# Four conditioned FFN layers on one core: routing's small products placed behind the down products of their unit, and the last group's routing dealt over other passes of layer 3

## The chip, the cores and the metric

The kernel runs on one core of a Trainium2 chip. The metric is the device time in microseconds of one execution; three runs of the kernel before gave a median of 786.41 us (785.91 to 787.48).

## What is computed

A tensor x of 64 batches, 32 channels and 512 features goes through four residual layers, x = x + ffn(cond(x)). Layer 0 is a grouped convolution and a mixture of 28 low-rank experts; layer 1 a linear layer with fake quantisation; layer 2 a gated FFN of width 1792; layer 3 a mixture of three experts of which two are used, chosen for a batch row by the first token of that row. Layers 1 to 3 first mix the channels by a matrix made from the condition vector. The part that the change touches, cut:

```python
def _L2_ffn_ref(x, W_gate, W_up, W_down):
    gate = jnp.einsum('bsh,mh->bsm', x, W_gate)
    up = jnp.einsum('bsh,mh->bsm', x, W_up)
    h = jax.nn.silu(gate) * up
    return jnp.einsum('bsm,hm->bsh', h, W_down)

def _L3_ffn_ref(h, gate_w, gate_b, w1, b1, w2, b2):
    ...
    modality_ratio = text_strength / (vision_strength + 1e-08)
    router_input = jnp.concatenate([h, modality_ratio], axis=-1)
    gate_scores = jax.nn.softmax(router_input @ gate_w + gate_b, axis=-1)
    top_val, top_idx = jax.lax.top_k(gate_scores, TOP_K)
    top_val = top_val / (jnp.sum(top_val, axis=-1, keepdims=True) + 1e-08)
    expert_out = _expert_outputs(h, w1, b1, w2, b2)      # tanh, gelu, silu experts
    ...
        j = top_idx[:, 0, i]
        moe_out = moe_out + top_val[..., i:i + 1] * expert_out[j, batch_idx]
```

## The kernel before

The 64 x 32 rows are cut into 16 tiles of 128 rows (four batches each) and, in layers 2 and 3, into four groups of four tiles. Every engine has its own program, written out by hand in the order in which it runs; semaphores tie them together, so the order of the code is the order of the work on each engine.

**Layer 2** runs groups s = 0 to 3 of 14 units m each. On TensorE (PE) a unit is 16 matmuls of gate and up (line 2004), then small work of the routing of the group before (s - 1), and then `down2(s, m - 2)` (line 1861), the eight matmuls of the down product two units back. ScalarE (ACT) takes the silu and the upper half of the hidden rows (`hh`, line 1052); VectorE (DVE) multiplies (line 1505), makes the lower half (`hl`, line 1507), and does its part of the routing after `hl` of the unit. The routing of a group, by units: `cond3` 2 to 5 on PE, `logits` 3 to 6 on DVE (three products with an accumulated sum, line 1356, and a sum of absolute values, line 1359), `router_sums` 7 on PE (line 1888) and `shares` and `others` on DVE, `class_rows` 8 on PE (line 1898) and `route_two` on DVE with the exponential on ACT (`route_exp`, line 1024), `classes` 9 on DVE. In the last group (s = 3) the rows of the first three groups are also put in order of their experts: `ranks(0)` in unit 10 on PE, `order_one(0)` on DVE, `permutation(0)` in unit 11 on PE (line 1920), `indices(0)` on DVE.

**Layer 3** goes over 16 tiles of rows in that order, in 34 passes p: tiles 0 to 13 hold rows that lack one expert each and take two passes, A (even p) and B (odd p); the last two tiles take three. A pass on PE is `pre3(p)` (line 1955), in an odd pass the transposes of the next tile (line 1932), `hidden3_t(p - 1)` (line 1966), and `down3(p - 2)` (line 1987). On DVE it is `b1_add` (line 1544), the lower halves (lines 1530 and 1550), `activated` (lines 1569 to 1576), and in an odd pass from 3 on `tile_out` (line 1592). After `indices(0)` the first ten tiles can be gathered; the routing of the last group, which is needed for tiles 10 to 15 alone, runs during passes 2 to 16 behind the pass's own work on each engine: `cond3(3, .)` in passes 2 to 5 on PE; on DVE `logits` in 3 to 10, `shares` 11, `others` 12, `route_two`, `classes` and `remaining` 13, `order_one(1)` 14, `order_two` 15, `indices(1)` 16; on PE `router_sums` 11, `class_rows` 13, `ranks(1)` 14, `left_ranks` 15, `permutation(1)` 16; on ACT `route_exp` 12. At the start of an A pass DVE reads two numbers of the tile's choice from memory into registers (`value_load`, line 1598).

GpSimd (POOL) splits late weights during the last group of layer 2, then issues `gather_t(0)` (line 756) and the other gathers; in layer 3 it does per tile: `scatter(t)` after `tile_out(t)`, the gathers of later tiles, and `bias_rows(t + 2)`, three times a scaling and an addition (lines 780 and 782), which DVE's `tile_out(t + 2)` needs. The queue of SP stores the last group's rows and then, after `route_two` has written its table, that table.

The order in a unit of layer 2 and in a pass of layer 3, on PE:

```python
                    if s == LAST and m == 11:
                        permutation(0)
                    if m >= LAG2:
                        down2(s, m - LAG2, s == 0)
...
                if p >= 2:
                    down3(p - 2, at2[p - 2])
                if p == 11:
                    router_sums(LAST)
```

Of the kernel before, what the change touches and what calls it, by code (L numbers as in the profile page):

```python
# [29 lines left out]
GT = 4  # L30
# [56 lines left out]
def build(nc, x_rows, x_taps, cond_t, fside, cw_t, conv_w, l0_w, l0_ga, l0_lb,  # L87
          mlp_w01, mlp_w2, mlp_b01, mlp_b2, mix_w, mix_b, l1_w, l1_b,
          wg, wu, wd, gate_w, gate_w_last, gate_b, w1, b1, w2, b2, out):
    with ExitStack() as ctx:  # L90
# [726 lines left out]
        def _(act):  # L817
# [281 lines left out]
            for p, (t, kind) in enumerate(PASSES):  # L1099
                if p + 1 == FIRST_PASS[t + 1] and t + 1 < SLOTS:  # L1100
                    tokens_hi(t + 1)
                if p >= 1:
                    hidden3_hi(p - 1)
                functions(p)
                if p == 0:
                    x3_last_hi(0)
                if 2 <= p < 2 + GT:
                    rows_out(LAST, p - 2)
                if 2 <= p < 1 + GT:
                    x3_last_hi(p - 1)  # L1110
                if p == 12:
                    route_exp(LAST)
# [14 lines left out]
        def _(dve):  # L1127
# [211 lines left out]
            def col(n, w=GT):  # L1339
                return rt[:, n:n + w]  # L1340
# [7 lines left out]
            def logits(c, k, experts=range(E3)):  # L1348
# [9 lines left out]
                if E3 - 1 in experts:  # L1358
                    v.tensor_reduce(rt[:, ABS + j:ABS + j + 1], tf[:, j], AX.X, ALU.add, apply_absolute_value=True).then_inc(s_lg, 1)

            def shares(c):

# [11 lines left out]

            def others(c):

# [8 lines left out]
                                rt[:, TMP + 36:TMP + 44].rearrange("p (q j) -> p q j", q=2),  # L1385
                                col(TMP + 28).unsqueeze(1).to_broadcast([P, 2, GT]), ALU.subtract).then_inc(s_dd, 1)

                a0, b0, c0 = (col(LL + 12 + GT * e) for e in range(E3))
# [50 lines left out]
            def remaining():  # L1439

                dve.wait_ge(s_clsd, GROUPS)
                route.link(v.tensor_scalar(few(NT, 1), few(TK0, 1), -1.0, 1.0, ALU.mult, ALU.add))
                v.tensor_scalar(clb[:], cls[:], few(NT, 1), 1.0, ALU.mult, ALU.mult).then_inc(s_clsd, 1)
# [54 lines left out]
            for s in range(GROUPS):  # L1498
                c = s - 1
                for m in range(MT):  # L1500
# [9 lines left out]
                    if s >= 1 and m == 7:  # L1510
                        shares(c)
                        others(c)
                    if s >= 1 and m == 8:
# [81 lines left out]
            for p, (t, kind) in enumerate(PASSES):  # L1595
# [16 lines left out]
                if 2 <= p < 1 + GT:  # L1612
                    x3_lo(p - 1)
                if 3 <= p < 3 + 2 * GT:
                    logits(LAST, (p - 3) // 2, ((0, 1), (2,))[(p - 3) % 2])
                if p == 11:
                    shares(LAST)
                if p == 12:
                    others(LAST)
                if p == 13:  # L1620
                    route_two(LAST)
                if p == 13:
                    classes(LAST)
                    remaining()
                if p == 14:
                    order_one(1)
                if p == 15:
                    order_two()
                if p == 16:
                    indices(1)  # L1630
# [5 lines left out]
        def _(pe):  # L1636
# [353 lines left out]
            for s in range(GROUPS):  # L1990
# [3 lines left out]
                for m in range(MT):  # L1994
# [16 lines left out]
                    if s >= 1 and 2 <= m < 6:  # L2011
                        cond3(c, m - 2)
                    if s >= 1 and m == 7:
                        router_sums(c)
# [4 lines left out]
                    if s == LAST and m == 11:  # L2019
                        permutation(0)  # L2020
                    if m >= LAG2:
                        down2(s, m - LAG2, s == 0)
                if s < LAST:
# [8 lines left out]
            for p, (t, kind) in enumerate(PASSES):  # L2032
# [17 lines left out]
                if p >= 2:  # L2050
                    down3(p - 2, at2[p - 2])
                if p == 11:
                    router_sums(LAST)
                if p == 13:
                    class_rows(LAST)
                if p == 14:
                    ranks(1)
                if p == 15:
                    left_ranks()
                if p == 16:  # L2060
                    permutation(1)
# [83 lines left out]
```

## Time and profile before

| | us |
|---|---|
| median of three runs | 786.41 (785.91 to 787.48) |
| the profiled execution | 786.86 |
| its span, first to last instruction | 785.1 |
| PE busy | 750.6 (96% of the span) |
| PE weight loads busy | 609.0 (78%) |
| DVE busy | 478.0 (61%) |
| ACT busy | 276.0 (35%) |
| POOL busy | 419.8 (53%) |
| layer 2, last group, unit 0 to 13 | 460.38 to 549.34 |
| layer 3, pass 0 to the end | 549.34 to 785.1 |

The span is measured from the first to the last instruction of one profiled execution; 1.76 us of that execution lie outside it. Matmuls are pipelined, so a busy PE can also be a PE at half its clock; the granted clock of a stretch (column PEclk, 1.00 is 2.4 GHz and 0.50 is 1.2 GHz) tells that. The rows read are in a section below.

### The profile page before, as it was taken

What the parts mean: (1) busy time and instruction counts of PE and PEld (TensorE: products, weight loads), DVE (VectorE), ACT (ScalarE), POOL (GpSimd) and SP (SyncE); (2) the same over time, 40 slices, a digit from 0 to 9 for tenths busy, and PEclk for the clock granted to TensorE, in tenths of its full rate; (3) what the DMA queues carried; (4) which work ended last, traced back from release to release, by engine and by line L of the source; (5) the groups of instructions that cost most, each with busy time, mean ns of one, the idle gap of its engine ahead of it and who ended that gap; (6) DMA issues with size and microseconds to landing.
All of it is one profiled execution on the core that took longest, in us unless ns stands there. A gap on an engine that the chain in (4) does not pass through costs nothing.

```text
span 785.1 us, 11128 instructions
## 1 busy us (share of the span) xinstructions
PE 750.6 (96%) x3616; PEld 609.0 (78%) x3631; DVE 478.0 (61%) x1038; ACT 276.0 (35%) x532; POOL 419.8 (53%) x449
## 2 busy tenths in 40 slices
PE   4999999999899999999999999899899988999997
PEld 3588878777688888888788888777688766888886
DVE  2556777668522255753477256874688888576633
ACT  6344445444432233242334243232342332233211
POOL 2476667775435532110411045778567866778871
PEclk9799999999999999999999999998999988999999
DMA  9346556644052013110330022324313211212110
GB/s 278 67 94 168 161 162 188 176 135 135 14 178 77 28 42 106 55 28 0 94 108 21 8 80 81 121 63 131 117 42 108 69 41 48 76 42 82 57 39 27
DMA packets 49335, 69.60 MB, mean 89 GB/s; under 512 B 25864, under 2 KB 26120, under 8 KB 49016
## 3 DMA queue, kind: packets, MB, share of 16 engines
q1 hardware_dynamic: 39520, 38.65, 16.5%
q0 software_dynamic: 9152, 29.69, 12.0%
q8 instruction: 31, 0.51, 0.3%
q10 hardware_dynamic: 608, 0.55, 0.2%
q14 instruction: 24, 0.20, 0.1%
HBM read 45.71 MB, written 17.66 MB: 81 GB/s over the span
## 4 chain that ended last, share of the span: by engine, by line
PE 74%; DVE 16%; issue 4%; ACT 3%; DVEq 1%; POOL 1%; DMA 1%; SPq 0%; ACTq 0%; POOLq 0%
PE bank L2004 23%; PE bank L1861 11%; PE bank L1702 8%; PE bank L1955 7%; PE bank L1987 7%; PE bank L1647 5%; PE bank L1740 3%; DVE junk L1356 2%; PE bank L1831 2%; PE bank L1772 1%; PE bank L1752 1%; PE bank L1966 1%; DVE sil L1544 1%; PE bank L1881 1%; DVE f L1575 1%
## 5 line engine op out<-in xcount | busy, mean ns | idle before, releaser
L1505 DVE TENSOR_TENSOR sil<-bank,sil 128x512 f32<-128x512 f32 x56 | 38.6, 690 | 99.5 <-PE bank L2004 99.5
L1955 PE MATMUL bank<-wda,xch 128*128 (+1 forms) x272 | 88.6, 408 | 3.9 <-DVE xcl L1530 3.9
L2004 PE MATMUL bank<-th,wgr 128*128 128x512 f32 x224 | 89.4, 399 | 2.3 <-POOL tl L563 1.8
L1861 PE MATMUL bank<-wda,hh 128*128 128x512 f32 x224 | 89.3, 399 | 0.0
L1861 PE MATMUL bank<-wda,hl 128*128 128x512 f32 x224 | 88.2, 394 | 0.0
L2004 PE MATMUL bank<-tl,wgr 128*128 128x512 f32 x224 | 88.2, 394 | 0.0
L2004 PE MATMUL bank<-th,wur 128*128 128x512 f32 x224 | 87.9, 392 | 0.0
L2004 PE MATMUL bank<-tl,wur 128*128 128x512 f32 x224 | 87.5, 391 | 0.0
L1052 ACT ACTIVATE hh<-sil 128x512 fp32r<-128x512 f32 x56 | 35.4, 632 | 110.1 <-DVE sil L1505 110.1
L782 POOL TENSOR_TENSOR raw<-raw,bias 128x512 f32<-128x512 f32 x48 | 67.1, 1397 | 4.0
L1044 ACT ACTIVATE sil<-bank 128x512 f32<-128x512 f32 x56 | 33.4, 597 | 100.2 <-PE bank L2004 100.2
L1507 DVE TENSOR_TENSOR hl<-sil,hh 128x512 fp32r<-128x512 f32 x56 | 44.5, 794 | 39.1 <-ACT hh L1052 39.1
L1955 PEld LDWEIGHTS bank<-wda,xch 128*128 128x128 f32 x272 | 53.1, 197 | 15.5 <-issue 4.3
L1987 PE MATMUL bank<-wgr,hth 128*128 (+1 forms) x136 | 56.1, 412 | 0.0
L1544 DVE TENSOR_TENSOR sil<-bank,b1c 128x512 f32<-128x512 f32 x34 | 23.4, 689 | 52.1 <-PE bank L1955 42.7
L1955 PE MATMUL bank<-wda,xcl 128*128 (+1 forms) x136 | 55.1, 405 | 0.0
L2004 PEld LDWEIGHTS bank<-th,wgr 128*128 128x128 f32 x224 | 42.7, 191 | 14.7 <-DVE tl L1312 2.4
L563 POOL TENSOR_TENSOR tl<-tf,th 128x512 fp32r<-128x512 f32 x8 | 12.0, 1519 | 78.1 <-ACT th L949 78.1
L1987 PE MATMUL bank<-wgr,htl 128*128 (+1 forms) x136 | 53.3, 392 | 0.0
L1987 PE MATMUL bank<-wur,hth 128*128 (+1 forms) x136 | 53.0, 390 | 0.0
L1084 ACT ACTIVATE hth<-bank 128x512 fp32r<-128x512 f32 x34 | 20.3, 597 | 84.0 <-PE bank L1966 83.9
L2004 PEld LDWEIGHTS bank<-th,wur 128*128 128x128 f32 x224 | 42.4, 189 | 9.1
(326 smaller groups left out, 1879.4 us busy)
## 6 DMA issues: line engine op xcount, KB each, us to landing
tap<-in_x_taps_dram SPq DMA_DIRECT2D x16, 260.0 KB, 2.8
xin<-in_x_rows_dram SPq DMA_DIRECT2D x16, 256.0 KB, 3.0
xd<-xo SPq DMA_DIRECT2D x16, 256.0 KB, 3.2
xc<-xd SPq DMA_DIRECT2D x16, 256.0 KB, 3.3
xres<-xd SPq DMA_DIRECT2D x4, 1024.0 KB, 5.6
xd<-xres SPq DMA_DIRECT2D x4, 1024.0 KB, 4.6
tsd<-tf SPq DMA_DIRECT2D x4, 1024.0 KB, 4.3
raw<-in_w_dram POOLq DMA_DIRECT2D x16, 256.0 KB, 3.1
```

The lines of the kernel that those rows point to most:

```text
L782: nc.gpsimd.tensor_tensor(xgb[:, t % 2], xgb[:, t % 2], tmpb[:], ALU.add).then_inc(ch_xb, 1)
L1044: nc.scalar.activation(sil[:, m % 2], p_pre[2 * m % 3][:], ACT.Silu).then_inc(s_sil, 1)
L1052: nc.scalar.activation(hh[:, m % HSLOTS], hf[:, m % 2], ACT.Copy).then_inc(s_hh, 1)
L1505: v.tensor_tensor(hf[:, m % 2], p_pre[(2 * m + 1) % 3][:], sil[:, m % 2], ALU.mult).then_inc(s_hf, 1)
L1507: v.tensor_tensor(hl[:, m % HSLOTS], hf[:, m % 2], hh[:, m % HSLOTS].bitcast(F32), ALU.subtract).then_inc(s_hl, 1)
L1544: v.tensor_tensor(s1[:, p % 2], bank[(p + 1) % 2][:], b1c[:, bass.ds(at, D)] if kind in "AB" else b1c[:, at:at + D], ALU.add).then_inc(s_s ...
L1647: last = mm(p_cv[:].rearrange("p (b n) -> p b n", b=BPT), w, x, start=(n == 0), stop=(n == 3 * SHIFTS - 1))
L1702: last = mm(dst, x[:, k], w[:, k, :], start=(n == 0), stop=(stop and n == 3 * PH - 1), skip_group_check=True)
L1861: last = mm(p_acc[j][:], h[:, m % HSLOTS, j * P:(j + 1) * P], wda[:, m * D:(m + 1) * D], start=(m == 0 and n == 0), stop=(m == MT - 1 and ...
L1955: last = mm(bank[(p + 1) % 2][:], x, y, start=(k == 0 and n == 0), stop=(k == KT - 1 and n == 2))
L1987: last = mm(out_, x, y, start=(begins and k == 0 and n == 0), stop=(ends and k == FT - 1 and n == 2))
L2004: last = mm(p_pre[(2 * m + b) % 3][:], w[:, (m * KT + kt) * P:(m * KT + kt + 1) * P], x[:, kt], start=(kt == 0 and n == 0), stop=(kt == KT ...
```

## The change

It moves instructions and adds or drops none (PE, DVE and ACT keep 3706, 993 and 468 rows of program).

In layer 2, on PE, `down2(s, m - 2)` now stands right behind the gate and up products of its unit (and behind `cond3`), ahead of `router_sums`, `class_rows`, `ranks(0)` and `permutation(0)`.

In layer 3, the last group's `logits` go in passes 3 to 8 instead of 3 to 10 (2, 3, 3, 2, 3, 3 instructions instead of two in each of eight passes); `others` is cut into `differences` (what the exponential needs) and `others` (the rest); and the steps stand at these passes:

| step | engine | before | now |
|---|---|---|---|
| `router_sums` | PE | 11 | 9 |
| `shares` | DVE | 11 | 9 |
| `differences` | DVE | 12 | 10 |
| `others` | DVE | 12 | 11 |
| `route_exp` | ACT | 12 | 11 |
| `class_rows` | PE | 13 | 12 |
| `classes`, `remaining` | DVE | 13 | 12 |
| `ranks(1)` | PE | 14 | 13 |
| `order_one(1)` | DVE | 14 | 13 |
| `left_ranks` | PE | 15 | 14 |
| `order_two` | DVE | 15 | 14 |
| `route_two` | DVE | 13 | 14, behind `order_two` |
| `permutation(1)` | PE | 16 | 15 |
| `indices(1)` | DVE | 16 | 15 |

```diff
@@ ScalarE, layer 3
-                if p == 12:
+                if p == 11:
                     route_exp(LAST)
@@ VectorE
+            LATE_LOGITS = {3: ((0, (0, 1)),), 4: ((0, (2,)), (1, (0,))), 5: ((1, (1, 2)),), 6: ((2, (0, 1)),),
+                           7: ((2, (2,)), (3, (0,))), 8: ((3, (1, 2)),)}
...
-            def others(c):
+            def differences(c):
...
                                 col(TMP + 28).unsqueeze(1).to_broadcast([P, 2, GT]), ALU.subtract).then_inc(s_dd, 1)
+
+            def others():
...
                         shares(c)
-                        others(c)
+                        differences(c)
+                        others()
...
-                if 3 <= p < 3 + 2 * GT:
-                    logits(LAST, (p - 3) // 2, ((0, 1), (2,))[(p - 3) % 2])
+                for k, experts in LATE_LOGITS.get(p, ()):
+                    logits(LAST, k, experts)
+                if p == 9:
+                    shares(LAST)
+                if p == 10:
+                    differences(LAST)
                 if p == 11:
-                    shares(LAST)
+                    others()
                 if p == 12:
-                    others(LAST)
-                if p == 13:
-                    route_two(LAST)
-                if p == 13:
                     classes(LAST)
                     remaining()
+                if p == 13:
+                    order_one(1)
                 if p == 14:
-                    order_one(1)
+                    order_two()
+                    route_two(LAST)
                 if p == 15:
-                    order_two()
-                if p == 16:
                     indices(1)
@@ TensorE, layer 2
                     if s >= 1 and 2 <= m < 6:
                         cond3(c, m - 2)
+                    if m >= LAG2:
+                        down2(s, m - LAG2, s == 0)
                     if s >= 1 and m == 7:
                         router_sums(c)
...
                     if s == LAST and m == 11:
                         permutation(0)
-                    if m >= LAG2:
-                        down2(s, m - LAG2, s == 0)
@@ TensorE, layer 3
-                if p == 11:
+                if p == 9:
                     router_sums(LAST)
+                if p == 12:
+                    class_rows(LAST)
                 if p == 13:
-                    class_rows(LAST)
+                    ranks(1)
                 if p == 14:
-                    ranks(1)
+                    left_ranks()
                 if p == 15:
-                    left_ranks()
-                if p == 16:
                     permutation(1)
```

On PE in unit 11 of the last group of layer 2, around `permutation(0)`, before (line 2004 is the up product, 1920 to 1923 the permutation, 1861 the down product):

```order
L2004 MATMUL bank<-th,wur 128x512
L2004 MATMUL bank<-tl,wur 128x512
L1920 MATMUL bank<-hot,bval 128x40
L1922 MATMUL bank<-hot,cls 1x10
L1923 MATMUL bank<-hot,cls 1x10
L1861 MATMUL bank<-wda,hh 128x512
L1861 MATMUL bank<-wda,hl 128x512
```

and now (the same lines are 2011, 1927 to 1930 and 1868):

```order
L1868 MATMUL bank<-wda,hh 128x512
L1868 MATMUL bank<-wda,hl 128x512
L1927 MATMUL bank<-hot,bval 128x40
L1929 MATMUL bank<-hot,cls 1x10
L1930 MATMUL bank<-hot,cls 1x10
L2011 MATMUL bank<-th,wgr 128x512
```

The eight down products (the last two stand here) moved from behind the permutation to ahead of it.

On DVE in layer 3, before, at the end of `activated` and of `differences`' part in pass 12 (lines 1378 to 1384 are that part, 1391 and after the rest of `others`):

```order
L1382 TENSOR_TENSOR rt<-rt 128x4
L1383 TENSOR_TENSOR rt<-rt 128x4
L1384 TENSOR_TENSOR rt<-rt 128x8
L1391 TENSOR_TENSOR rt<-rt 128x4
L1392 TENSOR_TENSOR rt<-rt 128x4
L1393 TENSOR_TENSOR rt<-rt 128x4
L1394 TENSOR_SCALAR rt<-rt 128x12
L1396 TENSOR_TENSOR rt<-rt 128x4 x3
L1398 TENSOR_TENSOR rt<-rt 128x4 x3
L1400 TENSOR_TENSOR rt<-rt 128x12
```

and now, from the end of `differences` in pass 10 to the start of `others` in pass 11 (1550 is `b1_add`, 1598 `tile_out`, 1396 the first line of `others`):

```order
L1386 TENSOR_TENSOR rt<-rt 128x4
L1387 TENSOR_TENSOR rt<-rt 128x8
L1550 REGISTER_ALU
L1550 ISA
L1550 TENSOR_TENSOR sil<-bank,b1c 128x512
L1536 TENSOR_TENSOR xcl<-bank,xch 128x512
L1556 TENSOR_TENSOR htl<-bank,hth 128x512
L1579 SCALAR_TENSOR_TENSOR f<-f,sil 128x512
L1581 TENSOR_SCALAR f<-f,xgg 128x512
L1582 SCALAR_TENSOR_TENSOR hw<-f,xgg 128x512
L1598 TENSOR_TENSOR ob<-bank,raw 128x512
L1396 TENSOR_TENSOR rt<-rt 128x4
```

A whole B pass with its `tile_out` now stands between the two parts, and `others` follows a `tile_out` instead of the end of an A pass.

On ACT in layer 3, before, from pass 11 to pass 13 (1024 is `route_exp`, 1093 the tanh, 1095 the gelu):

```order
L1084 ACTIVATE hth<-bank 128x512
L1093 ACTIVATE f<-sil 128x512
L1095 ACTIVATE f<-sil 128x512
L1024 ACT_TABLE_LOAD
L1024 ACTIVATE rt<-rt 128x8
L1077 ACTIVATE xch<-bank 128x512
L1084 ACTIVATE hth<-bank 128x512
L1093 ACTIVATE f<-sil 128x512
L1095 ACT_TABLE_LOAD
L1095 ACTIVATE f<-sil 128x512
```

and now:

```order
L1084 ACTIVATE hth<-bank 128x512
L1093 ACTIVATE f<-sil 128x512
L1095 ACTIVATE f<-sil 128x512
L1024 ACT_TABLE_LOAD
L1024 ACTIVATE rt<-rt 128x8
L1084 ACTIVATE hth<-bank 128x512
L1093 ACTIVATE f<-sil 128x512
L1095 ACT_TABLE_LOAD
L1095 ACTIVATE f<-sil 128x512
```

The exponential with its table load moved one pass up, and the load that brings the gelu's table back moved from the gelu of a B pass (13) to that of an A pass (12).

## Rows read from the trace of the kernel before

**Rows 1.** The page, part 4: the chain that ended last, shares by engine

```profile
PE 74%; DVE 16%; issue 4%; ACT 3%; DVEq 1%; POOL 1%; DMA 1%; SPq 0%; ACTq 0%; POOLq 0%
```

**Rows 2.** Windows, layer 2: span, then PE, PEld, DVE, ACT, POOL busy, PEclk, DMA, GB/s

```profile
498.22:506.75 8.53, 6.41 (x31) 5.10 (x30) 6.92 (x15) 1.86 (x3) 7.39 (x10) 1.00 0.23 69
...
524.69:535.10 10.41, 8.14 (x32) 6.25 (x31) 9.29 (x24) 1.23 (x2) 8.85 (x12) 0.78 0.24 76
535.10:541.59 6.49, 6.49 (x25) 5.25 (x24) 1.28 (x3) 1.23 (x2) 5.68 (x7) 0.83 0.30 81
```

**Rows 3.** The chain in a unit without waits: start us, us, what

```profile
438.46 1.81 PE bank L1861 x8
440.27 3.63 PE bank L2004 x16
```

**Rows 4.** Timeline of PE, last group: start us, us, idle before and its releaser

```profile
504.13 0.39 PE L1888 MATMUL bank<-rt,mvis 128*128 128x4 f32 x2 [2.12 <-DVE rt L1359]
...
530.76 0.65 PE L1920 MATMUL bank<-hot,bval 64*128 64x40 f32 x2 [2.27 <-DVE hot L1466]
...
547.04 0.60 PE L1932 MATMUL bank<-ident,xc 128*128 128x128 f32 x4
```

**Rows 5.** Timeline of DVE, last group of layer 2

```profile
510.50 0.17 DVE L1401 TENSOR_SCALAR rt<-rt 128x12 f32<-128x12 f32 x1
...
522.50 0.69 DVE L1505 TENSOR_TENSOR sil<-bank,sil 128x512 f32<-128x512 f32 x1 [1.64 <-PE bank L2004]
...
529.37 1.33 DVE L1466 TENSOR_SCALAR hot<-iota,srt 64x40 f32<-64x40 f32 x1
```

**Rows 6.** Source view of the token gathers, line 756: issue to landing

```profile
DMA to landing us min/median/max: 3.3/3.5/5.2
```

**Rows 7.** Timeline of POOL: the first gather, and one bias addition of layer 3

```profile
536.95 1.06 POOL L756 DMA_INDIRECT xc<-tsd,idx  x1 [0.16 <-issue]
...
637.67 1.29 POOL L782 TENSOR_TENSOR raw<-raw,bias 128x512 f32<-128x512 f32 x1
```

**Rows 8.** Windows of passes 13, 16, 18 and 19 of layer 3

```profile
634.09:645.09 11.00, 7.52 (x41) 6.08 (x40) 10.44 (x26) 4.35 (x8) 8.09 (x9) 0.91 0.16 50
...
662.69:670.91 8.22, 8.22 (x34) 6.36 (x34) 5.43 (x12) 1.75 (x4) 3.58 (x4) 0.79 0.19 65
...
677.41:683.34 5.93, 5.93 (x29) 4.90 (x28) 4.18 (x7) 1.64 (x3) 3.84 (x5) 1.00 0.41 132
683.34:689.68 6.34, 6.34 (x33) 5.34 (x32) 3.03 (x5) 2.13 (x4) 5.94 (x6) 1.00 0.15 45
```

**Rows 9.** DVE by lines, 592.04 to 662.2 us: busy, mean ns, idle before

```profile
L1544 DVE TENSOR_TENSOR sil<-bank,b1c 128x512 f32<-128x512 f32 x10 | 6.9, 686 | 7.6 <-issue 7.5
```

**Rows 10.** Windows around single routing pieces of DVE: span, busy of each engine

```profile
509.19:510.67 1.48, 1.35 (x6) 0.77 (x5) 1.34 (x14) 1.45 (x2) 0.00 (x0) 1.00 0.00 0
639.68:643.51 3.83, 0.91 (x5) 0.41 (x3) 3.69 (x13) 1.18 (x3) 3.33 (x4) 0.95 0.00 0
655.46:661.02 5.56, 4.99 (x26) 3.85 (x25) 5.28 (x16) 1.09 (x2) 5.18 (x5) 1.00 0.02 3
512.58:518.73 6.15, 6.15 (x29) 5.09 (x28) 5.91 (x16) 1.78 (x2) 5.63 (x6) 1.00 0.16 45
648.74:650.76 2.02, 2.02 (x10) 1.64 (x9) 1.78 (x16) 0.00 (x0) 1.35 (x2) 0.70 0.03 10
671.02:672.45 1.43, 1.43 (x7) 1.17 (x8) 1.36 (x5) 0.00 (x0) 1.32 (x2) 1.00 0.00 0
```

**Rows 11.** Timeline of DVE in layer 3

```profile
637.72 1.25 DVE L1381 TENSOR_TENSOR rt<-rt 128x4 f32<-128x4 f32 x1
...
646.95 0.49 DVE L1575 TENSOR_SCALAR f<-f,xgg 128x512 f32<-128x512 f32 x1 [0.84 <-ACT f L1095]
...
667.43 0.69 DVE L1544 TENSOR_TENSOR sil<-bank,b1c 128x512 f32<-128x512 f32 x1 [1.48 <-PE bank L1955]
```

**Rows 12.** Timeline of ACT: the reload after the exponential

```profile
644.99 1.28 ACT L1095 ACT_TABLE_LOAD   x1
```

## Prediction

> **What bounds the kernel now.** I read the chain of waits first: PE has 74% of it and DVE 16% [rows 1], so an edit pays where DVE ends a wait of PE, and two stretches have such waits. The first is the last group of layer 2. A unit without waits takes 3.63 us of gate and up and 1.81 us of down, 5.44 us in all [rows 3]; unit 7 takes 8.53, unit 11 10.41 and unit 12 6.49 [rows 2]. The timeline of PE says why: `router_sums` waits 2.12 us for DVE, `permutation` waits 2.27 us for DVE's `hot` [rows 4], and around the second wait the granted clock falls to 0.78 and 0.83, a mix of the 1.2 and 2.4 GHz levels [rows 2]. Around the first wait it stays at 1.00 [rows 2], so a wait of two us does not always bring it down.
>
> The second stretch is passes 6 to 17 of layer 3. Once the routing is over, an A pass takes 5.93 us and a B pass 6.34, a pair 12.27; pass 13 takes 11.00 and pass 16 8.22 [rows 8]. Who sets that? From 592.04 to 662.2 us the idle time ahead of DVE's ten `b1_add` is 7.6 us, nearly all of it `issue`, that is the register loads of five tiles and not PE [rows 9]. DVE has no other wait there but 0.84 us for a gelu [rows 11]. DVE works without a pause, so PE's wait in pass 13 is a consequence: to take it away alone gives nothing, and layer 3 becomes shorter only as far as DVE's own work does. Only at pass 16 does DVE wait for PE, 1.48 us [rows 11], when PE runs at a clock of 0.79 [rows 8].
>
> **The change, part by part.** *Layer 2, down product first.* No instruction is added; 1.81 us of work now stands ahead of each small product, and the product's readers get it up to 1.81 us later.
>
> Unit 7: of the wait of 2.12 the down product fills 1.81, so unit 8 starts 1.81 earlier. Unit 8: `class_rows` needs DVE's line 1401, which ends at 510.50 + 0.17 = 510.67 [rows 5] whatever PE does, and with the down product already done behind it unit 9 also starts about 1.8 earlier. Unit 10: DVE's product of that unit had itself waited 1.64 us for PE [rows 5]; PE is now early enough, so DVE's chain moves up by 1.64, and `hot`, which ended at 529.37 + 1.33 = 530.70 [rows 5], ends at 529.06. Unit 11 starts at 524.69 - 1.84 = 522.85, is through its down product at 528.29, and waits 0.8 instead of 2.27 us. With 0.75 for the permutation, unit 12 starts at 529.85 instead of 535.10. So short a wait should leave the clock up, as the longer one in unit 7 did; then unit 12 takes 5.44 instead of 6.49, and unit 13 starts 5.25 + 1.05 = **6.3 us earlier**. If the clock falls all the same, 10.41 + 6.49 - 2 x 5.44 - 2.27 - 0.75 = 3.0 of this is not had, and 3.3 are left.
>
> What is late next is the first token gather. POOL issues it at 536.95 when its weight splits are done, not when the indices are [rows 7]; gathers land 3.3 to 5.2 us after issue, 3.5 at the median [rows 6], that is at 540.25 to 542.15. PE's first transposes move from 547.04 [rows 4] to 540.74. At the median nothing is lost, at the worst 1.4. I take 0. The readers of the small products (`shares`, `classes`, `order_one`, each queued on DVE behind the lower half of its unit) are hidden by that half: for `order_one(0)`, `ranks` is done at about 522.6 and the lower half only at 525.34 - 1.64 = 523.7. In the groups s = 1 and 2 I cost the move at nothing, since DVE is ahead of PE there; without that cover it is 1.81 each.
>
> *Layer 3.* The sum is made on DVE, over what it has to do up to the end of pass 15, when it has caught up. Where POOL works matters: an operation of 128x4 elements takes 1.25 us when an addition of POOL (1.29) runs beside it [rows 11, 7]. The pieces and the same or near pieces without POOL [rows 10]:
> - Rest of `others`, from behind an A pass to behind a `tile_out`, after which POOL only issues DMAs: 3.83 with POOL, 1.48 without. Bounds 0 and -2.3; I take **-2.3**, since `route_two` took 2.02 in just that place.
> - `order_one(1)`, also from an A to a B pass: 5.56 now. `route_two` with as many instructions takes 2.02 in a B pass, but has shorter chains. Bounds 0 and -3.5; I take 3.0 us for it, **-2.5**.
> - `route_two`, from a B to an A pass: 2.02 now, 6.15 beside POOL in layer 2. Bounds 0 and +4.1; I take the middle, **+2.0**. Behind it SP stores its table a pass later; the gathers that read it are those of tiles 10 and up, issued from pass 17 on: nothing.
> - `indices(1)` comes into the stretch, where pass 16 had room for it: bounds 0 and +1.4; I take **+1.4** [rows 10].
> - The gelu's table load of 1.28 [rows 12] now falls in an A pass, where DVE has less to do before it needs the gelu. Before, it cost 0.84 [rows 11]. Bounds 0 and +0.4; **+0.4**.
> - `logits`: the same 16 operations, but four passes get a third. Each third one can meet POOL for up to 1.25 [rows 11]. Bounds 0 and +5.0; I take one in four or so, **+1.0**.
>
> The sum on DVE is 0.0. The Trainium skill, SBUF — State Buffer, section "SBUF: two separate sides", says that VectorE and GpSimd share a pair of ports as an exclusive lock, and that the loser is blocked for the whole of the other's instruction. The 1.25 beside 1.29 us agrees; taken strictly, the rule speaks against the third logits and against `route_two` in an A pass, which is my first rival.
>
> `class_rows` now waits for `others` one DVE piece of 1.5 us and a `tile_out` behind the pass's `activated`, under the transposes and `down3` of PE, so its wait should go; as said, this alone gives nothing. What is had is the tail: pass 16 took 8.22 against 5.93, 2.3 more, of which some is the permutation (it moves to pass 15, where PE waits for DVE anyway) and the rest the low clock. Bounds 0 and -2.3; without the long wait of pass 13 I take **-1.5**.
>
> Sum: -6.3 + 0.0 - 1.5 = -7.8. The profiled execution took 786.86 us, its span 785.1 and 1.76 around it, and lies 0.45 above the median of 786.41. 786.86 - 7.8 = 779.1, and **778.6** against the median.
>
> **The rivals.**
> 1. *POOL blocks DVE.* All four third logits meet an addition: +5.0 instead of +1.0, so 782.6. For it: POOL was busy 5.18 of the 5.56 us of `order_one` [rows 10]. Against: DVE's operations follow each other closely, and POOL can as well be the one that waits.
> 2. *Layer 2 gives half.* The clock falls in unit 11 all the same: 3.0 of the 6.3 are lost, 781.6. For it: it fell with the wait of 2.27. Against: 0.8 is far shorter.
> 3. *Better.* `order_one` takes 2.0 (-1.0), `route_two` stays at 2.0 (-2.0), no logits are blocked (-1.0), the whole tail goes (-0.8): 773.8.
> 4. *Slower: the clock in layer 3.* With more on DVE in passes 4 to 9, PE waits a little in each pass from 6 on, and each pass then runs as pass 16 did, 2.3 over [rows 8]. From the fourth such pass the 7.8 are gone; with six it is 778.6 + 13.8 = 792.4. For it: the low clock stands beside waits for DVE [rows 2, 8]. Against: unit 7 had 2.12 of wait at 1.00, and a slow PE under a busy DVE costs nothing.
> 5. *It does not do what it says.* `ranks` come 1.8 us later by the new order, so `order_one(0)` starts later and PE waits for `hot` as before. It decides once `ranks` is over 1.1 late (523.7 - 522.6). Then layer 2 gives 1.8, layer 3 loses the 1.5 by some blocked operations: about 786.
>
> **How the numbers follow.** Chances: the forecast 0.47, rival 1 0.20, rival 2 0.10, rival 3 0.12, rival 4 0.05, rival 5 0.06. The range of 774.0 to 784.8 takes in the first four with the bounds of their costs partly added (rival 1 with 2 us more on `route_two` is 784.6) and leaves out 4, 5 and the edges. A measurement of this kernel tells 0.2%, 1.6 us, from no change; so faster is below 784.8: 0.47 + 0.20 + 0.10 + 0.12 = 0.89. Within 0.2%: 0.06, rival 5. Slower: 0.05, rival 4.
>
> **What would show it.** Right: unit 7 near 6.7 us, unit 11 near 7, unit 12 at 5.44 and PEclk 1.00 there; no idle PE over 1 us before `permutation(0)`; PE's first token transposes at about 541; pass 16 near 6 us. On DVE: rest of `others` near 1.5, `order_one(1)` near 3. Wrong: PEclk under 0.9 in units 11 and 12; pass pairs of 14 us and more from 4 to 9; `route_two` of 6 us; DVE waiting for `cls` in pass 12; the transposes of tile 0 waiting for their gather.

## The result and the profile after

The changed kernel takes 783.83 us (median of seven runs, 781.76 to 785.65), the kernel before 786.47 (seven runs beside them): ratio 0.9963, interval 0.9945 to 0.9981. So 2.6 us are gained where 7.8 were forecast. The profiled execution is the slowest of the seven, 785.65 (span 783.9), so its trace shows 1.2 us of gain, not 2.6. The new lines push the line numbers: gate and up are now L2011, down L1868, first products of a pass L1962.

The chain of waits, by engine, stands against [rows 1]:

```profile
PE 69%; DVE 13%; issue 6%; POOL 5%; ACT 3%; DMA 2%; DVEq 1%; SPq 0%; POOLq 0%; ACTq 0%
```

PE's share has fallen, `issue` and POOL have grown: the part of the end that PE sets became smaller. Where the rest lies the shares do not say.

**Layer 2 did what was said, in this pair of executions.** Windows of units 7, 11 and 12 in the changed kernel (columns as in [rows 2]) and PE's timeline at the places of [rows 4]:

```profile
498.38:504.94 6.56, 6.30 (x32) 5.01 (x30) 5.61 (x10) 1.35 (x3) 5.74 (x7) 1.00 0.29 86
522.82:529.05 6.23, 6.23 (x33) 4.85 (x31) 5.42 (x16) 1.09 (x2) 5.38 (x8) 1.00 0.29 84
529.05:534.62 5.57, 5.57 (x28) 4.61 (x25) 4.25 (x10) 1.37 (x3) 4.78 (x6) 1.00 0.32 94
```

```profile
504.25 0.39 PE L1895 MATMUL bank<-rt,mvis 128*128 128x4 f32 x2 [0.26 <-DVE rt L1359]
...
528.52 0.41 PE L1927 MATMUL bank<-hot,bval 64*128 64x40 f32 x2
...
540.69 0.66 PE L1939 MATMUL bank<-ident,xc 128*128 128x128 f32 x4 [0.47 <-DMA xc<-tsd,idx]
```

The wait before `router_sums` is 0.26 instead of 2.12, `permutation` has no wait at all instead of 2.27, the clock is 1.00 in all three units, and the first token transposes wait 0.47 for their gather at 540.69 (541 was said). Pass 0 starts at 543.04 instead of 549.34, 6.30 earlier (6.45 from the start of the group, which is 0.15 later here).

**Layer 3 gave it back.** The table is worked out from PE's first product of each pass in the two profiled executions:

| stretch, us | before | after | difference |
|---|---|---|---|
| unit 0 of the last group to pass 0 | 88.96 | 82.51 | -6.45 |
| passes 0 to 2 | 19.52 | 21.44 | +1.92 |
| passes 3 to 9 | 45.46 | 50.52 | **+5.06** |
| passes 10 to 19 | 75.36 | 73.44 | -1.92 |
| passes 20 to 32 | 79.46 | 79.49 | 0.03 |

The loss is in passes 3 to 9, where only the logits (and in pass 9 `router_sums` and `shares`) came in. Windows of these seven passes, of the kernel before and then of the changed one:

```profile
568.86:614.32 45.46, 45.46 (x223) 37.63 (x221) 37.79 (x62) 17.18 (x31) 34.47 (x30) 1.00 0.24 77
```

```profile
564.48:615.00 50.52, 46.97 (x229) 38.06 (x227) 42.70 (x68) 17.19 (x31) 37.03 (x33) 1.00 0.22 69
```

The first column after the span is PE: before, PE was busy for 45.46 of 45.46 us. The prediction looked at DVE from pass 6 on and found no pause; PE had none either. Now PE is idle for 3.55 us of the 50.52; the other 1.5 us of the 5.06 are busy time of PE, `router_sums` among it. The third column is DVE: 42.70 - 37.79 = 4.91 us more work, and the stretch is 5.06 longer. The time in which DVE is not busy stayed (45.46 - 37.79 = 7.67 and 50.52 - 42.70 = 7.82): ahead of `b1_add` (L1544, now L1550) 4.9 and 4.4 us of it are `issue`, the register loads, and 1.2 a wait for PE in pass 3. The added work did not go into it. The granted clock is 1.00 in both.

What DVE's 4.9 us are, by its lines over the same windows (busy us, mean ns), before and after:

```profile
L1356 DVE SCALAR_TENSOR_TENSOR junk<-tf,gwc 128x512 f32<-128x512 f32 x9 | 6.7, 740 | 0.1
L1544 DVE TENSOR_TENSOR sil<-bank,b1c 128x512 f32<-128x512 f32 x7 | 4.8, 686 | 6.2 <-issue 4.9 <-PE bank L1955 1.2
...
L1573 DVE SCALAR_TENSOR_TENSOR f<-f,sil 128x512 f32<-128x512 f32 x4 | 3.0, 741 | 0.0
```

```profile
L1356 DVE SCALAR_TENSOR_TENSOR junk<-tf,gwc 128x512 f32<-128x512 f32 x12 | 11.0, 919 | 0.1
L1550 DVE TENSOR_TENSOR sil<-bank,b1c 128x512 f32<-128x512 f32 x7 | 4.8, 690 | 6.3 <-issue 4.4 <-PE bank L1962 1.2 <-DVE junk L1356 0.6
...
L1579 DVE SCALAR_TENSOR_TENSOR f<-f,sil 128x512 f32<-128x512 f32 x3 | 3.1, 1036 | 0.0
```

Three more logits at 0.74 are 2.2 us, twelve that take 0.18 longer are 2.1, one more reduction 0.69. Of the other operations some grew and some shrank (the product L1573, now L1579, from 741 to 1036 ns, the scaling L1575, now L1581, from 1166 to 627), which comes to about nothing. Pass 7 shows how an operation grows: three operations of 0.68, 0.48 and 0.75 us (their lengths where POOL's arithmetic is cut, e4 below) take 4.3 beside three of POOL, and PE waits. In the kernel before the same three took 3.3 (0.76, 1.51 and 1.07), and PE did not wait.

```profile
598.34 1.74 DVE L1579 SCALAR_TENSOR_TENSOR f<-f,sil 128x512 f32<-128x512 f32 x1
600.01 0.92 DVE L1581 TENSOR_SCALAR f<-f,xgg 128x512 f32<-128x512 f32 x1
600.96 1.63 DVE L1582 SCALAR_TENSOR_TENSOR hw<-f,xgg 128x512 f32<-128x512 f32 x1
```

```profile
598.26 1.28 POOL L782 TENSOR_TENSOR raw<-raw,bias 128x512 f32<-128x512 f32 x1
599.64 1.01 POOL L780 TENSOR_SCALAR bias<-b2c,xgg 128x512 f32<-128x512 f32 x1
600.73 1.32 POOL L782 TENSOR_TENSOR raw<-raw,bias 128x512 f32<-128x512 f32 x1
```

```profile
602.65 0.66 PE L1973 MATMUL bank<-ident,hw 128*128 128x128 f32 x4 [1.50 <-DVE hw L1582]
```

The other pieces, in the windows that answer to [rows 10] (rest of `others`, `order_one`, `route_two`, `indices`), and pass 16, which answers to [rows 8]:

```profile
632.65:634.19 1.54, 1.54 (x11) 1.26 (x10) 1.40 (x13) 0.60 (x1) 1.07 (x1) 1.00 0.00 0
646.87:648.85 1.98, 1.98 (x12) 1.64 (x11) 1.70 (x15) 0.60 (x1) 1.31 (x2) 1.00 0.00 0
654.82:659.70 4.88, 3.31 (x19) 2.41 (x17) 4.64 (x16) 0.77 (x2) 3.81 (x4) 1.00 0.00 0
663.78:664.56 0.78, 0.78 (x3) 0.65 (x2) 0.71 (x6) 0.00 (x0) 0.41 (x1) 0.50 0.00 0
...
661.04:669.81 8.77, 8.77 (x29) 6.98 (x30) 5.94 (x14) 2.06 (x4) 3.83 (x4) 0.67 0.21 61
```

```profile
661.04 1.22 PE L1962 MATMUL bank<-wda,xch 128*128 x2 [2.91 <-DVE xcl L1536]
```

The first and second fell as far as said or further, and `indices` costs 0.78 where 1.4 was said; `route_two` rose from 2.02 to 4.88. DVE comes out of it late, PE waits 2.91 us for `xcl` at the start of pass 16 and runs that pass at a clock of 0.67.

### The profile page after: what moved, and what is told of

Read it like the earlier page. It is cut to its first block, busy times and chain, and to the rows that moved or that the text cites. A ratio compares the mean times of both kernels' runs of the same rounds, so it can differ in the third digit from the quotient of the medians.

```text
span 783.9 us, 11128 instructions
## 1 busy us (share of the span) xinstructions
PE 747.6 (95%) x3616; PEld 603.8 (77%) x3631; DVE 479.5 (61%) x1038; ACT 275.9 (35%) x532; POOL 417.5 (53%) x449
## 4 chain that ended last, share of the span: by engine, by line
PE 69%; DVE 13%; issue 6%; POOL 5%; ACT 3%; DMA 2%; DVEq 1%; SPq 0%; POOLq 0%; ACTq 0%
PE bank L2011 20%; PE bank L1868 9%; PE bank L1709 8%; PE bank L1962 8%; PE bank L1994 7%; PE bank L1654 4%; PE bank L1747 3%; PE bank L1838 2%; POOL wur L662 2%; PE bank L1779 1%; PE bank L1759 1%; DMA tap<-in_x_taps_dram 1%; DVE junk L1356 1%; PE bank L1973 1%; DVE tl L1312 1%
## 5 line engine op out<-in xcount | busy, mean ns | idle before, releaser
L1962 PE MATMUL bank<-wda,xch 128*128 (+1 forms) x272 | 88.3, 407 | 8.4 <-DVE xcl L1536 5.7
L2011 PE MATMUL bank<-th,wgr 128*128 128x512 f32 x224 | 89.1, 398 | 2.4 <-POOL tl L563 1.8
L1868 PE MATMUL bank<-wda,hh 128*128 128x512 f32 x224 | 87.5, 391 | 0.0
L2011 PE MATMUL bank<-th,wur 128*128 128x512 f32 x224 | 87.4, 390 | 0.0
L2011 PE MATMUL bank<-tl,wgr 128*128 128x512 f32 x224 | 87.3, 390 | 0.0
L1868 PE MATMUL bank<-wda,hl 128*128 128x512 f32 x224 | 87.2, 389 | 0.0
L2011 PE MATMUL bank<-tl,wur 128*128 128x512 f32 x224 | 87.2, 389 | 0.0
L1962 PEld LDWEIGHTS bank<-wda,xch 128*128 128x128 f32 x272 | 52.6, 196 | 20.5 <-issue 9.6
L1550 DVE TENSOR_TENSOR sil<-bank,b1c 128x512 f32<-128x512 f32 x34 | 23.5, 691 | 55.1 <-PE bank L1962 35.0
L1962 PE MATMUL bank<-wda,xcl 128*128 (+1 forms) x136 | 55.0, 405 | 0.0
L2011 PEld LDWEIGHTS bank<-th,wgr 128*128 128x128 f32 x224 | 42.0, 188 | 14.4 <-DVE tl L1312 2.6
L2011 PEld LDWEIGHTS bank<-th,wur 128*128 128x128 f32 x224 | 42.1, 188 | 8.9
```

Of the source, the lines that this page charges most:

```text
L1868: last = mm(p_acc[j][:], h[:, m % HSLOTS, j * P:(j + 1) * P], wda[:, m * D:(m + 1) * D], start=(m == 0 and n == 0), stop=(m == MT - 1 and ...
L1962: last = mm(bank[(p + 1) % 2][:], x, y, start=(k == 0 and n == 0), stop=(k == KT - 1 and n == 2))
L2011: last = mm(p_pre[(2 * m + b) % 3][:], w[:, (m * KT + kt) * P:(m * KT + kt + 1) * P], x[:, kt], start=(kt == 0 and n == 0), stop=(kt == KT ...
```

## The experiments

All twelve were timed beside the kernel before, four kernels on one chip at a time; its medians there were 786.37, 786.49 and 785.64. Ratios are to the kernel before; 0.001 is 0.79 us. The theory after the traces: layer 2 gives its 6.3 us; in layer 3 POOL's arithmetic on the bias rows lengthens DVE's operations, and the new dealing costs what it does by that. The rival: nothing in layer 3 costs by itself, the early start is what is lost there.

**e1, the layer 2 part alone.**

```
 (kernel before)
+                    if m >= LAG2:
+                        down2(s, m - LAG2, s == 0)
                     if s >= 1 and m == 7:
                         router_sums(c)
...
-                    if m >= LAG2:
-                        down2(s, m - LAG2, s == 0)
```

> The kernel before with nothing but the down product moved ahead of the small products of its unit. Theory (layer 2 gives its 6.3 us, 1.9 of them are lost again in passes 1 and 2, and the other moves in layer 3 cost about 3 on DVE): 6.3 - 1.9 = 4.4 us under the kernel before, ratio 0.9944, faster than the whole change. My prediction's own terms: 6.3 us, 0.992. Rival (the early start itself is lost in layer 3, whatever is done there): 2.6 us as with the whole change, 0.9967.

781.79 us, ratio 0.9938 (0.9914 to 0.9961): 4.9 us, near the theory, and by the medians 2.0 us under the whole change; the intervals of the two ratios overlap.

**e2, the layer 3 part alone.**

```
 (changed kernel)
-                    if m >= LAG2:
-                        down2(s, m - LAG2, s == 0)
                     if s >= 1 and m == 7:
 ...
                         permutation(0)
+                    if m >= LAG2:
+                        down2(s, m - LAG2, s == 0)
```

> The kernel before with nothing but the routing of the last group dealt over other passes of layer 3. Theory: DVE works without a pause from pass 4 to 15 and now takes 3.0 us longer there, so about 3 us slower, ratio 1.004. My prediction's terms: 0.0 on DVE and -1.5 in the tail, 0.998. Rival (the early start is what is lost): no change, 1.000.

789.85 us, ratio 1.0042 (1.0024 to 1.006): 3.3 us slower. The early start is not what is lost; the moves in layer 3 cost by themselves. Its twelve executions spread from 786.51 to 791.70, and the trace is that of the fastest.

**e3 and e4, POOL's arithmetic cut from 512 columns to 8, in the kernel before and in the changed one.** The rest of the second bias is then missing from the output.

```
-tensor_scalar(tmpb[:], b2c[:, e * D:(e + 1) * D], xgg...
-tensor_tensor(xgb[:, t % 2], xgb[:, t % 2], tmpb[:], ALU.add)
+tensor_scalar(tmpb[:, 0:8], b2c[:, e * D:e * D + 8], xgg...
+tensor_tensor(xgb[:, t % 2][:, 0:8], xgb[:, t % 2][:, 0:8], tmpb[:, 0:8], ALU.add)
```

> The kernel before, with the two operations of POOL for each bias row in layer 3 cut from 512 columns to 8 (the rest of the second bias is left out of the output). Theory (POOL's operations block those of DVE, and DVE sets passes 4 to 15): DVE's 85.3 us from b1_add of pass 4 to the end of pass 15 shrink towards PE's own 12.27 us per pair, so 6 to 10 us faster, ratio 0.987 to 0.992. Rival (DVE's own work and the order of its queue set the time, POOL's operations do not): under 2 us faster, above 0.997.

> The changed kernel, with the same cut in POOL's bias rows (the rest of the second bias is left out of the output). Theory: without the blocking the moves in layer 3 cost nothing, so that this kernel is 5 to 8 us under the kernel before with the same cut, 12 to 17 under the kernel before itself, ratio 0.978 to 0.985. Rival (the moves cost what they cost by the order of DVE's queue, not by POOL): again some 2.6 us under the kernel before with the same cut.

e3: 775.51 us, 0.9856 (0.983 to 0.9882), 10.9 us under the kernel before, a little more than expected. e4: 769.85, 0.9787 (0.9761 to 0.9813), so 5.7 us under e3. Without POOL's arithmetic the change is worth twice what it is worth with it. The windows of passes 3 to 9, of e3 and then of e4:

```profile
569.12:614.34 45.22, 45.22 (x223) 37.65 (x222) 33.66 (x63) 16.94 (x31) 19.62 (x30) 1.00 0.25 77
```

```profile
563.79:609.59 45.80, 45.80 (x229) 38.23 (x227) 36.13 (x70) 17.04 (x31) 20.04 (x30) 1.00 0.24 76
```

The added logits are in e4 too (DVE 36.13 against 33.66), and the stretch is only 0.58 longer. So the 5 us need both: work put on DVE, and POOL's arithmetic, beside which DVE has no room for it. A wait for the bias rows is not what e3 gives back: in the kernel before and in the changed one the operation of DVE that reads them, `tile_out`, waits for PE alone (6.2 us in three waits in both). In e4 a logit takes 687 ns, against 919 in the changed kernel, in e2 and in e5:

```profile
L1356 DVE SCALAR_TENSOR_TENSOR junk<-tf,gwc 128x512 f32<-128x512 f32 x12 | 8.2, 687 | 0.1
```

The Trainium skill, SBUF — State Buffer, section "SBUF: two separate sides", has VectorE (in an operation with two SBUF inputs or in a two-port mode) and GpSimd hold a shared pair of ports as an exclusive lock, the loser blocked for the whole of the other's instruction. The lengths agree: 1.74 us for an operation of 0.68 is that and 1.06 more, and the addition of POOL that had started 0.08 us ahead of it took 1.28.

**e5, e1 and the early logits alone**; `LATE_LOGITS` is the change's table.

```
 (e1)
-                if 3 <= p < 3 + 2 * GT:
-                    logits(LAST, (p - 3) // 2, ((0, 1), (2,))[(p - 3) % 2])
+                for k, experts in LATE_LOGITS.get(p, ()):
+                    logits(LAST, k, experts)
```

> The kernel of e1 (down product first) with the logits alone dealt over passes 3 to 8 as in the change; all other routing stays where it was before. Theory: the third logits put into A passes stand beside POOL's additions, and some 1.7 us of blocking come on top of the kernel of e1: 783.5, ratio 0.9963 to the kernel before. My prediction's term for the logits: +1.0, so 782.8. Rival (the loss of layer 3 lies in the pieces after the logits alone): as e1, 781.8, ratio 0.994.

785.54 us, 0.9985 (0.9966 to 1.0004), 3.7 us over e1. Both numbers expected were too small, the theory's 1.7 as well as the prediction's 1.0. The window of passes 3 to 9 in its trace:

```profile
561.97:613.31 51.34, 46.61 (x223) 37.26 (x221) 44.35 (x68) 16.95 (x31) 39.69 (x36) 1.00 0.22 68
```

Its profiled execution took 781.30, the second fastest of twelve, and gets 4.1 us back in passes 10 to 19 (71.29 us against 75.36 in e1); ten of the other eleven, which no trace shows, took 784.66 and more. So that trace shows the loss in passes 3 to 9, and the price in the whole kernel comes from the medians; why two executions got it back stays open.

**e6, another dealing: nearly all pieces in B passes.** PE's small products and the exponential move with them.

```
+LATE_LOGITS = {3: ((0, (0, 1, 2)),), 5: ((1, (0, 1, 2)),), 7: ((2, (0, 1, 2)),), 9: ((3, (0, 1, 2)),)}
 ...
-                if p == 9:
-                    shares(LAST)
-                if p == 10:
-                    differences(LAST)
 ...
+                if p == 11:
+                    shares(LAST)
+                    differences(LAST)
+                    others()
+                if p == 13:
+                    classes(LAST)
+                    remaining()
+                    route_two(LAST)
+                if p == 15:
+                    order_one(1)
+                if p == 16:
+                    order_two()
+                if p == 17:
+                    indices(1)
```

> The changed kernel with another dealing of the last group's routing: whole logits in the B passes 3, 5, 7, 9, shares, differences and the rest in 11, class counts and route_two in 13, order_one in 15, order_two in 16, indices in 17, so that nearly all stands behind a tile_out, when POOL issues DMAs. Theory (what POOL does beside a piece sets its length): passes 4 to 16 take 2 to 4 us less than in e1, so 778 to 780, ratio 0.989 to 0.992. Rival (DVE's own sum of work sets the time, the place of a piece does not matter): as the whole change or e1, 782 to 784, ratio 0.994 to 0.997.

777.51 us, 0.9893 (0.9874 to 0.9912): as the theory had it, by the medians 4.3 us under e1 and 6.3 under the change. Where a piece stands decides.

**e7 and e8, the bias products on ScalarE**, in e1 and in the changed kernel. POOL keeps three additions per tile.

```
+nc.scalar.activation(prod[e], b2c[:, e * D:(e + 1) * D], ACT.Copy, scale=xgg[:, t % 4, g:g + 1])
-nc.gpsimd.tensor_scalar(tmpb[:], b2c[...], xgg[...], 1.0, ALU.mult, ALU.mult)
-nc.gpsimd.tensor_tensor(xgb[:, t % 2], xgb[:, t % 2], tmpb[:], ALU.add)
+nc.gpsimd.tensor_tensor(xgb[:, t % 2], xgb[:, t % 2], prod[e], ALU.add)
```

> The kernel of e1, with the products of the second bias and the gates made by ScalarE (which is idle for two thirds of layer 3), so that POOL has three additions per tile instead of three products and three additions: 4.2 us of POOL's arithmetic in the place of 7.0. The output is whole. Theory (the blocking goes with POOL's busy time): about 40% of the 11 us that e3 gave back, some 4.5 us under e1, so 777, ratio 0.988. Rival (ScalarE becomes late, tanh and gelu stand behind the products): no gain on e1 or a loss, 782 or more, ratio above 0.994.

> The changed kernel, with the products of the second bias made by ScalarE as in e7. Theory: the extra of the change over e1 (2 us) shrinks with the blocking to about 1, so 778, ratio 0.989 to 0.990. Rival (the extra has nothing to do with POOL): still 2 us over e7, 779 or more.

e7: 778.79 us, 0.9906 (0.9881 to 0.9931), 2.5 us under e1, half of what was expected. e8: 780.24, 0.9927 (0.9905 to 0.9948), 1.7 us over e7; between the theory's 1 and the rival's 2 that tells nothing.

**e9, the pieces of the change with the logits as before**, so that every later piece stands two passes later than in the change.

```
-                for k, experts in LATE_LOGITS.get(p, ()):
-                    logits(LAST, k, experts)
-                if p == 9:
+                if 3 <= p < 3 + 2 * GT:
+                    logits(LAST, (p - 3) // 2, ((0, 1), (2,))[(p - 3) % 2])
+                if p == 11:
                     shares(LAST)
-                if p == 10:
+                if p == 12:
                     differences(LAST)
 ...
```

> The changed kernel with the logits dealt as before (16 operations over passes 3 to 10), and all pieces behind them as in the change, two passes later, so each in the same kind of pass (A or B). Theory after e5 (the logits, put closer together beside POOL's additions, are the main cost of the change in layer 3, and the other pieces gain about what the prediction said): 1.7 to 2.9 us under e1, 779 to 780, ratio 0.990 to 0.992. Rival (the pieces behind the logits cost too): e1 or more, 782 to 784, ratio 0.994 to 0.997.

779.21 us, 0.9921 (0.99 to 0.9941), as the theory had it. Passes 3 to 9 take 45.56 us again:

```profile
564.53:610.09 45.56, 45.50 (x222) 37.64 (x221) 37.80 (x62) 17.17 (x31) 36.47 (x32) 1.00 0.24 76
```

With e5 this gives the term its size: the early logits cost 0.0047 or 3.7 us on top of e1, and 0.0042 or 3.3 us when only they and the two passes of delay are between the kernels.

**e10, e6 with the logits as before**; `router_sums`, which needs the last of them, goes from pass 10 to 11.

```
-                for k, experts in LATE_LOGITS.get(p, ()):
-                    logits(LAST, k, experts)
+                if 3 <= p < 3 + 2 * GT:
+                    logits(LAST, (p - 3) // 2, ((0, 1), (2,))[(p - 3) % 2])
```

> The kernel of e6 with the logits dealt as before, in thirds over the passes 3 to 10, so that four single logits stand in A passes. Theory (an operation in an A pass meets POOL): some 1 to 2 us over e6, 778.5 to 779.5, ratio 0.990 to 0.991. Rival (the whole gain of e6 comes from the pieces behind the logits): as e6, 777.5, ratio 0.989 or less.

777.44 us, 0.9882 (0.9862 to 0.9903): the rival. Whole logits in B passes are no better than thirds in all; the gain of e6 is that of the later pieces.

**e11, e6 and the products on ScalarE**: the edits of e6 and of e7 together.

> The kernel of e6 and the products of the second bias on ScalarE, as in e7; the output is whole. Theory: what POOL still blocks in e6 shrinks, 1 to 3 us under e6, 774.5 to 776.5, ratio 0.985 to 0.987. Rival (POOL's additions, issued when the products are there, now start earlier and stand beside the pieces behind tile_out): as e6 or over it, 777.5 and more.

777.35 us, 0.9897 (0.9874 to 0.9919): the rival here too. Once the pieces stand well, less arithmetic on POOL brought nothing more. The trace shows one place where it costs: POOL's additions now stand back to back, beside them DVE's `xll` takes 1.75 us, and PE waits 1.84 ahead of the channel mix of the last group (`cond3`), which needs `xll`.

```profile
577.96 2.97 POOL L781 TENSOR_TENSOR raw<-raw,ag 128x512 f32<-128x512 f32 x2
...
579.73 1.75 DVE L1554 TENSOR_TENSOR xll<-xres,xlh 128x512 fp32r<-128x512 f32 x1
...
581.57 0.47 PE L1899 MATMUL bank<-xlh,bdh 128*128 128x512 f32 x1 [1.84 <-issue]
```

Pass 5 takes 10.72 us there against 7.41 in e6, where `xll` takes 0.68 and PE does not wait; e7 and e8 have the wait too, 1.63 us in both. Whether this is all that e11 loses was not tried.

**e12, the change with `route_two` in pass 15.**

```
                 if p == 14:
                     order_two()
-                    route_two(LAST)
                 if p == 15:
+                    route_two(LAST)
                     indices(1)
```

> The changed kernel with route_two alone moved from pass 14 (A) to pass 15 (B), ahead of the indices. In the trace of the change it takes 4.88 us in pass 14, before it took 2.02 in a B pass. Theory (the place of a piece sets its length): 2 to 3 us under the changed kernel, 781 to 782, ratio 0.993 to 0.994. Rival (what it no longer loses is lost by the indices behind it, or by PE's wait for them): no change, 783.8, ratio 0.9965.

780.53 us, 0.9933 (0.9915 to 0.9952), 2.4 us under the change by the ratios, as the theory had it. Windows of pass 16 and of `route_two` in its trace:

```profile
657.82:663.87 6.05, 6.05 (x31) 5.00 (x29) 4.85 (x22) 0.60 (x1) 3.98 (x4) 1.00 0.22 55
660.27:662.24 1.97, 1.97 (x12) 1.67 (x11) 1.73 (x16) 0.60 (x1) 1.31 (x2) 1.00 0.00 0
```

The same piece takes 1.97 instead of 4.88, and pass 16 takes 6.05 instead of 8.77 with no low clock: the tail hung on this one piece.

Of the kernels with the whole output e10, e6 and e11 are the fastest, 1.0 to 1.2% under the kernel before; nothing here tells between them.

## Why the prediction was wrong

The sign was right and the time lay in the range, but the size was off by 5 us. The step that failed most is the price of the early logits, +1.0: they cost 3.3 to 3.7. The runs split the change in three, by their ratios:

| part | forecast, us | measured, us |
|---|---|---|
| layer 2 (e1) | -6.3 | -4.9 |
| the other pieces and the tail (e9 against e1, two passes later than in the change) | -2.5 | -1.3 |
| logits (the change against e9) | +1.0 | +3.3 |
| sum | -7.8 | -2.9 |

By the medians the change gives 2.6. Each ratio is known to about 0.002, 1.6 us, so the middle part is not clear of nothing. By the prediction's own steps:

- **Layer 2, -6.3.** The mechanism was right, and pass 0 does start 6.3 us earlier than in the one profiled execution before. But 1.9 us of that was a draw of that execution. e2 and e3 have the old order of layer 2, and their stretch from unit 0 to pass 0 takes 87.03 and 87.07 us, not 88.96; e2's windows of units 7, 11 and 12, against [rows 2]:

```profile
499.12:506.80 7.68, 6.41 (x31) 5.10 (x30) 6.54 (x13) 1.45 (x3) 6.33 (x9) 1.00 0.26 78
525.07:535.11 10.04, 7.74 (x31) 5.96 (x30) 8.92 (x22) 1.23 (x2) 8.52 (x11) 0.83 0.26 79
535.11:540.58 5.47, 5.47 (x26) 4.50 (x24) 1.70 (x5) 1.23 (x2) 4.77 (x7) 1.00 0.36 96
```

  Unit 12 runs at 1.00 there without any change, and in unit 7 `router_sums` waits 1.27 us instead of 2.12. All eleven kernels with the new order take 81.98 to 82.51. So the part is worth 5.0 in the traces and 4.9 in the runs of e1; the 1.05 put down to the clock of unit 12 should have been a bound and not a term, and so should part of the wait in unit 7.
- **Logits, +1.0.** This is the step that failed. The runs put it at 3.3 to 3.7 us, the trace at 5.06 in passes 3 to 9. It was costed as blocked operations only, since "the same 16 operations" would cancel within a sum on DVE up to pass 15. On DVE they cancel in part (4.91 more in passes 3 to 9, and by the windows of the single passes 2.93 less in passes 10 to 16, where other pieces became shorter too), in time still less. In passes 3 to 9 PE was at 45.46 of 45.46: passes 6, 7 and 8 took 5.93, 6.34 and 5.90 us already before, and passes without routing take 5.93 and 6.34 [rows 8]. And DVE, with POOL beside it, had only time that the added work did not fill. So nearly each us added there made PE wait. The passes 10 to 19, from which the work went and where waits and the clock of PE set part of the time, are 1.9 shorter with all moves together. The reading that failed is that DVE, since it works without a pause, sets the time; it was never held against PE's busy time of the same stretch. The dealing of the logits alone divides the traces: passes 3 to 9 take 50.52, 50.56, 51.34 and 51.18 us in the change, e2, e5 and e12, and 45.46, 45.75, 45.56 and 45.41 in the kernel before, e1, e9 and e10.
- **`route_two`, +2.0.** 2.9 by its window, 2.4 by e12 with the tail that hangs on it: somewhat over the middle that was taken, under the bound of 4.1.
- **The tail, -1.5.** Not had: pass 16 went from 8.22 to 8.77. Its wait came from `route_two` of pass 14, as e12 shows; I had costed them apart.
- **Rest of `others` -2.3, `order_one` -2.5, `indices` +1.4, gelu +0.4.** 1.54 against 3.83 is -2.3; 1.98 against 5.56 is -3.6; 0.78 was paid for `indices`: these were right or too careful. The gelu now costs 1.48 us of wait instead of 0.84, 0.6 more, which is over its bound of 0.4.
- **Passes 0 to 2**, costed at nothing, took 1.9 more in this execution. Pass 2 took 9.56 us at a clock of 0.68, against 8.30; e2, e3 and others (next section but one) show that this stretch is a draw in either kernel.

Of the rivals, the first came nearest: it had the logits at +5.0, 782.6, and 784.6 with 2 us more on `route_two`. Its reason, POOL blocking DVE, is the half of the cause that e4 shows. The other half, that neither PE nor DVE had room in these passes, stood in none as a price: rival 4 had PE wait there for the added work, but put the cost on the clock. Rival 4 did not come: PEclk is 1.00 in passes 8 and 9 although PE waits there. The sign named in advance for a wrong sum, a pair of passes of 14 us and more between 4 and 9, is in the trace: passes 4 and 5 take 6.61 + 7.71 us, 8 and 9 7.63 + 9.10.

## What to carry to other kernels

Before work is moved into a stretch "where the engine is busy anyway", put the busy time of every engine against the span of that stretch: where two are full, as here, work moved in can be paid at once, and it is not sure that the place it came from gives it back. Where two engines block each other, the length of a piece goes with what the other engine does at that time; choose the place by that (here, behind the step after which POOL only issues DMAs), and test the place of one piece at a time. A saving that rests on a low clock in one execution is a bound until a second execution shows it.

## What the runs showed of the hardware

The clock after a wait is not settled by the wait's length. Pass 2 starts behind a wait of 2.07 us in the kernel before, 2.03 in e2 and 2.07 in e3, and takes 8.30 us at a clock of 0.79, 6.76 at 1.00 and 9.50 at 0.68. PE's first product of pass 2 and the window of that pass, in the changed kernel, in e2 and in e3:

```profile
554.92 0.79 PE L1962 MATMUL bank<-wda,xch 128*128 x1 [2.65 <-issue]
...
554.92:564.48 9.56, 9.56 (x32) 7.62 (x32) 5.42 (x7) 2.56 (x5) 8.73 (x9) 0.68 0.12 45
```

```profile
559.60 0.73 PE L1962 MATMUL bank<-wda,xch 128*128 x2 [2.03 <-DVE xcl L1536]
...
559.60:566.36 6.76, 6.76 (x31) 5.58 (x32) 5.55 (x7) 2.57 (x5) 6.21 (x6) 1.00 0.00 1
```

```profile
559.62 0.79 PE L1955 MATMUL bank<-wda,xch 128*128 x1 [2.07 <-DVE xcl L1530]
...
559.62:569.12 9.50, 9.50 (x31) 7.67 (x32) 3.89 (x7) 2.55 (x5) 2.31 (x6) 0.68 0.00 1
```

So this one pass spreads over 2.8 us from one execution to another, as much as the whole change gains. And POOL, which has 1% of the chain of waits in the kernel before [rows 1], holds 10.9 us of it by its arithmetic on the bias rows (e3): here an engine that made another's operations longer did not show as a wait.
